# Second attention's bias rows split on 64 partitions and laid out by DMA; its decay table masked in 16 instructions

## Chip, cores and metric

One Trainium2 chip, all 8 cores. Each pair of cores takes one of the four sequences; the even core of a pair gives the output of the first five tiles of 128 tokens, the odd core that of the other three, for which it needs all eight in the first block. The metric is the device time of the slowest core, in microseconds (us), from the launch to the last store. The cores exchange nothing.

## The reference, cut to what matters

```
x  = L0_attn_x                                     # (4, 1024, 128)
xn = layernorm(x)
x  = x + L0_attn(xn) + L0_ffn(xn)                  # softmax attention, 16 heads of 8; linear with 6-bit block quantization
xn = layernorm(x)
x  = x + L1_attn(xn) + L1_ffn(xn)

def L1_attn(x):                                    # 16 heads of 64
    q, k, v = silu(x @ Wq), silu(x @ Wk), silu(x @ Wv)   # q, k then l2-normalized per head
    g    = sigmoid(x @ Wf - dt_bias)               # dt_bias: 1024 values
    beta = sigmoid(x @ Wb)
    A    = exp(-exp(A_log))                        # one decay per head
    for t: o_t = (q_t @ state) * g_t ; state = A * state + beta_t * outer(k_t, v_t)
    gate = sigmoid(x @ Wg + bg)                    # bg: 1024 values
    return (rmsnorm(o) * norm_w * gate) @ Wo

def L1_ffn(x): 6 layers of (windowed softmax attention + gelu feed-forward), each with a residual
```

The recurrence is computed in chunks of 128 tokens: within a chunk, query t sees key j < t with the weight A^(t-1-j). That table of 128 x 128 per head is `Dec`: exp of a distance, times a mask that is 1 where j < t and else 0 (`before`). The distance is clipped at 0, so the mask is what makes the upper part zero.

## The kernel before

The program has four blocks, one after the other, with a barrier of all engines between them: `l0_phase` (first attention and the quantized linear), `l1_attn_phase` (the decayed attention), `l1_ffn_phase` (six layers, the longest) and `store_phase`. Within a block each engine runs its own list of instructions in the order written, and semaphores tie the lists together. Where code depends on the core's part, `by_plan` branches; even cores run 5 query tiles in `l0_phase`, odd cores 8.

**l0_phase.** DVE normalizes the 8 tiles of tokens (`norm`, L736), and for each tile turns the projected q, k, v into bf16 parts (`parts`, L743). Then, for each query tile of 128 tokens and each of 16 heads, PE makes scores (`half_scores`, L591), DVE takes their row maximum (`maximum`, L798, reading PSUM), PE recomputes the scores with the maximum taken off (`exponents`, L603), ACT takes exp (L493) and PE multiplies by the values (`values`, L616). Once a tile DVE joins the 16 maxima and writes them as bf16 parts into `Qtok` (`add_maxima`, L805 to L811); PE can't turn that tile's queries before (L552). In the tile after, DVE divides (L816, L817), adds the residual (`residual`: L824, L826, L827) and normalizes for the next block (`norm2`: L712 to L729), in small pieces between the maxima.

**POOL in l0_phase** (L338). It clears buffers (L352 clears `Qtok`), quantizes the weight (`quantize`, 15 instructions of 128x128, L205 to L221, each awaited before the next by `ch.do`), waits for `u_ready`, and quantizes the 8 token tiles in 120 such instructions. Then come the steps that the change touches. It waits for `t_set`, which ACT raises once its `tables` (L437 to L446) have filled `Dec`, and multiplies all 128x2048 elements of `Dec` by the mask in one instruction (L373). Then it prepares the bias rows of `l1_attn_phase`. There PE adds a bias to a projection by one more matmul of 96 rows of ones with `bparts` (L1064), a tile of 96 partitions that is zero but on partitions 0, 32 and 64, which hold the bias as three bf16 parts whose sum has float32's precision. Partitions 0, 32 and 64 are filled so: both bias vectors of 1024 are loaded into `brow` broadcast to 96 partitions (L185, L186); the first is negated (L377); `ones` and `bparts` are set (L378, L379); and for each of 2 vectors and 3 parts the row is cast to bf16 on all 96 partitions (L382), the one row wanted is copied to `bparts` (L383), and the part is subtracted from `brow` (L384). `bparts` lies in memory of `Wo[:, 1]`, which is free until the last block, so the trace prints it as `Wo`; the temporary `btmp` lies in `W1` and prints as `W`; `Dec` prints as `Wqkv`. After it POOL copies the normalized tiles to `XA` as ACT finishes each (L391).

**SP in l0_phase** issues the loads of this block, and then by `load_later` (L178) all those of the later ones: 17 that count on `attn1_in` (the last is `rev`), then those of the last block up to its first layer's weights. Nothing else stands on its queue until the last block.

Of the kernel before, what the change touches and what calls it, by code (L numbers as in the profile page):

```python
# [17 lines left out]
BF16 = mybir.dt.bfloat16  # L18
I32 = mybir.dt.int32
ALU = mybir.AluOpType  # L20
# [4 lines left out]
P = 128  # L25
B, T, C = 4, 1024, 128
NT = T // P
HEADS = 16
# [16 lines left out]
INNER = HEADS * D1  # L45
# [55 lines left out]


ATTN1_IN = 16 * 17
FFN_IN = 16 * 7
AW, FW = 16 * 2, 16 * 3

# [71 lines left out]
def load_later(sp, io, keep):  # L178

    load = lambda dst, src: sp.dma_start(dst, src).then_inc(keep["attn1_in"], 16)  # L180
    for k, n in enumerate(("Wq", "Wk", "Wv", "Wf", "Wg")):
        load(keep["W5"][:, k, :], io["L1_attn_" + n])
    load(keep["wb"][:], io["L1_attn_Wb"])
    load(keep["wo1"][:], io["L1_attn_Wo"].rearrange("(c p) n -> p c n", p=P))
    load(keep["brow"][:, 0, :], io["L1_attn_dt_bias"].partition_broadcast(96))  # L185
    load(keep["brow"][:, 1, :], io["L1_attn_bg"].partition_broadcast(96))  # L186
    load(keep["alog"][:], io["L1_attn_A_log"].partition_broadcast(P))
    load(keep["alogF"][0:D1, :], io["A_log_pairs"][0].partition_broadcast(D1))
    load(keep["alogF"][D1:P, :], io["A_log_pairs"][1].partition_broadcast(D1))
    load(keep["nw"][:], io["L1_attn_norm_w"].partition_broadcast(P))  # L190
    for n in ("dist", "before", "trow", "rev"):
        load(keep[n][:], io[n])
    for k in keep["rot"]:
        sp.dma_start(keep["rot"][k][:], io[k]).then_inc(keep["ffn_in"], 16)
    for n in ("mask", "ffn_cols"):
        sp.dma_start(keep[n][:], io[n]).then_inc(keep["ffn_in"], 16)
    sp.dma_start(keep["qk_scales"][:].rearrange("p l d -> p (l d)"),
                 io["qk_scales"].partition_broadcast(P)).then_inc(keep["ffn_in"], 16)
    load_attn_weights(sp, io, keep, 0)
    load_ffn_weights(sp, io, keep, 0)  # L200
# [39 lines left out]
def l0_phase(nc, io, keep):  # L240
# [3 lines left out]
    with ExitStack() as ctx:  # L244
        sem = lambda n: ctx.enter_context(nc.semaphore(n))
# [63 lines left out]
        s = {n: sem("l0_" + n) for n in names}  # L309
# [10 lines left out]
        def _(sp):  # L320
# [9 lines left out]
            sp.dma_start(fbias[:], io["L0_ffn_bias"].partition_broadcast(P)).then_inc(s["w_in"], 16)  # L330
            sp.dma_start(X[:, 1:NT, :], tiles_of_x[:, 1:NT, :]).then_inc(s["x_rest"], 16)
            load_later(sp, io, keep)

        W_IN = 16 * 10

# [3 lines left out]
        def _(pool):  # L339
# [8 lines left out]
            for x in (XA, XB):  # L348
# [9 lines left out]
            ch = Chain(pool, s["p_chain"])  # L358
# [2 lines left out]
            quantize(pool, ch, blocks(u[:, NT]), wide(mx6[:, NT]), blocks(wdq[:]), blocks(ua[:]), blocks(ug[:]))\  # L361
                .then_inc(s["w_quant"], 1)
            pool.wait_ge(s["w_quant"], 1)
            pool.wait_ge(s["u_ready"], 1)
            for i in range(NT):
                quantize(pool, ch, blocks(u[:, i]), wide(mx6[:, i]), blocks(u[:, i]), blocks(ua[:]), blocks(ug[:]))\
# [3 lines left out]

            pool.wait_ge(s["t_set"], 1)
            dec = keep["Dec"].rearrange("p a c t -> p (a c) t")
            pool.tensor_tensor(dec, dec, keep["before"][:].unsqueeze(1).broadcast_to([P, HEADS, P]), ALU.mult)\  # L373
                .then_inc(s["t_set"], 1)

            brow, bparts, btmp = keep["brow"], keep["bparts"], keep["btmp"]
            ch.do(pool.tensor_scalar(brow[:, 0, :], brow[:, 0, :], -1.0, None, ALU.mult))  # L377
            ch.do(pool.memset(keep["ones"][:], 1.0))  # L378
            ch.do(pool.memset(bparts, 0.0))  # L379
            for k in range(2):  # L380
                for r in (0, 32, 64):
                    ch.do(pool.tensor_copy(btmp, brow[:, k, :]))  # L382
                    ch.do(pool.tensor_copy(bparts[r:r + 1, k, :], btmp[r:r + 1]))  # L383
                    ch.do(pool.tensor_tensor(brow[:, k, :], brow[:, k, :], btmp, ALU.subtract))  # L384

            def follow(plan):

# [493 lines left out]
def l1_attn_phase(nc, io, keep):  # L881
# [3 lines left out]
    with ExitStack() as ctx:  # L885
        sem = lambda n: ctx.enter_context(nc.semaphore(n))
# [3 lines left out]
        bparts, ones, Dec, decT, A128, kdec = (keep[n] for n in ("bparts", "ones", "Dec", "decT", "A128", "kdec"))  # L890
# [31 lines left out]
        s = {n: sem("l1_" + n) for n in names}  # L922
# [8 lines left out]
        def _(pool):  # L931
            pool.wait_ge(w_in, ATTN1_IN)

# [116 lines left out]
        @block.tensor  # L1050
        def _(pe):
            pe.wait_ge(w_in, ATTN1_IN)

            def follow(plan):
                none, outs, shift = counts(plan)
# [958 lines left out]
def build(nc, io):  # L2014
    with ExitStack() as ctx:
        sb = lambda n, s, d=F32: ctx.enter_context(nc.sbuf_tensor(n, s, d))
        sem = lambda n: ctx.enter_context(nc.semaphore(n))
# [18 lines left out]

            "part": sb("part", [1, 1], I32), "part_in": sem("part_in"),

            "attn1_in": sem("attn1_in"), "ffn_in": sem("ffn_in"),
            "aw_in": [sem("aw_in0"), sem("aw_in1")], "fw_in": [sem("fw_in0"), sem("fw_in1")],  # L2040
        }

# [1 line left out]
        keep["decT"] = keep["Wqkv"][:, 1, 2 * INNER:3 * INNER].rearrange("p (c t) -> p c t", t=P)  # L2044
        rows = lambda x: x.bitcast(BF16)[0:96]
        keep["bparts"] = rows(keep["Wo"][:, 1].rearrange("p c n -> p (c n)")).rearrange("p (b n) -> p b n", b=2)
        keep["btmp"] = rows(keep["W1"][:, 1])[:, 0:INNER]
        with ExitStack() as inner:
            early = lambda n, s, d=F32: inner.enter_context(nc.sbuf_tensor(n, s, d))
            keep["XN"] = early("XN", [P, NT, P])  # L2050
            keep["W5"], keep["wb"], keep["wo1"] = early("W5", [P, 5, INNER]), early("wb", [P, HEADS]), early("wo1", [P, NCH, C])
            keep["brow"] = early("brow1", [96, 2, INNER])
            l0_phase(nc, io, keep)
            l1_attn_phase(nc, io, keep)
        l1_ffn_phase(nc, io, keep)
# [85 lines left out]
```

## Time and profile before

| | us |
|---|---|
| median of 3 runs (lowest, highest) | 1121.65 (1119.51, 1124.53) |
| the profiled execution, its own time | 1120.52 |
| its span on the slowest cores (0 and 3) | 1118.7 |
| spans of cores 0 to 7 | 1118.7, 1118.1, 1116.2, 1118.7, 1112.7, 1112.9, 1113.3, 1116.0 |
| busy on core 3: PE, DVE, ACT, POOL | 900.7, 884.1, 617.9, 388.0 |
| mean granted clock, core 0, core 3 | 0.946, 0.939 |

The span runs from the first to the last instruction of a core; the execution's own time is 1.8 us longer. Busy shares are averages over four blocks with different limits; the rows further down are all from `l0_phase`, which is over between 250 and 259 us on an even core and lasts longer on an odd one. A granted clock of 1 is 2.4 GHz for PE, 0.5 is 1.2 GHz. Unless said otherwise, times are of core 3, counted from the start of its span.

### The profile page before, as it was taken

How to read it: one execution, taken by the hardware profiler on the slowest of the kernel's cores; microseconds unless marked ns; L12 is line 12 of the kernel's file. 1: busy time of each engine (PE TensorE's matmuls, PEld its weight loads, DVE VectorE, ACT ScalarE, POOL GpSimd, SP SyncE). 2: the span in 40 equal slices, each digit the busy share in tenths (PEclk: the TensorE clock that was granted, in tenths of full speed). 3: DMA queues.
4: the chain of work that ended last, by engine and by line, in shares of the span. 5: the costliest groups of instructions: out<-in, count | busy, mean ns of one | idle time of the engine just before them, and what ended most of it. 6: DMA issues, size and time to landing. Idle time of an engine off the chain costs nothing. (4 is left out here: it accounts for less than half of the span.)

```text
span 1118.7 us, 24277 instructions; the slowest of 8 cores (1112.7 to 1118.7 us)
## 1 busy us (share of the span) xinstructions
PE 900.7 (81%) x9467; PEld 585.6 (52%) x9467; DVE 884.1 (79%) x1762; ACT 617.9 (55%) x1034; POOL 388.0 (35%) x653
## 2 busy tenths in 40 slices
PE   2678757777888846798998999898898989898973
PEld 1315535563566633455565656556565656555562
DVE  7987697623987755889888998898889888988952
ACT  1745535565555303465666666656656666665651
POOL 6088970002222126423423332343243233323410
PEclk9999868897999976999999999999999999999995
DMA  7500000000000021121134114311421242121110
GB/s 191 136 1 2 2 1 2 2 3 2 1 1 1 1 92 42 39 68 48 39 93 116 40 39 124 86 39 41 135 72 39 58 133 58 40 72 44 39 40 16
DMA packets 37811, 55.81 MB, mean 50 GB/s; under 512 B 7024, under 2 KB 19822, under 8 KB 36910
## 3 DMA queue, kind: packets, MB, share of 16 engines
q1 hardware_dynamic: 30918, 43.56, 15.6%
q10 hardware_dynamic: 6760, 10.48, 2.9%
q8 instruction: 83, 1.36, 0.5%
q14 instruction: 50, 0.41, 0.1%
HBM read 22.23 MB, written 0.33 MB: 20 GB/s over the span
## 5 line engine op out<-in xcount | busy, mean ns | idle before, releaser
L1617 PE MATMUL PR<-Wqkv,XA 128*128 128x512 f32 x360 | 196.5, 632 | 50.5 <-DVE t2q L1810 30.1
L1431 POOL TENSOR_TENSOR qc<-qc,t2q 128x512 f32<-128x512 f32 x60 | 75.1, 1273 | 327.7 <-DVE t2q L1810 327.7
L798 DVE TENSOR_REDUCE mxh<-pS 128x1 f32<-128x512 f32 x144 | 91.2, 682 | 33.1 <-PE pS L591 30.5
L1617 PEld LDWEIGHTS PR<-Wqkv,XA 128*128 128x128 f32 x360 | 55.1, 193 | 113.2 <-issue 99.2
L493 ACT ACTIVATE PT<-pE 128x1024 f32<-128x1024 f32 x80 | 79.7, 1026 | 32.3 <-PE pE L603 32.2
L1519 ACT ACTIVATE kT<-PS 64x512 f32<-64x512 f32 x120 | 71.0, 592 | 34.4 <-PE PS L1633 33.5
L1529 ACT ACTIVATE E<-E 128x512 f32<-128x512 f32 x60 | 37.8, 630 | 84.8 <-DVE E L1874 84.8
L1809 DVE TENSOR_TENSOR qc<-PR,t_cos_q 128x512 f32<-128x512 f32 x60 | 41.5, 691 | 47.8 <-PE PR L1617 25.9
L1431 POOL TENSOR_TENSOR kc<-kc,t2k 128x512 f32<-128x512 f32 x60 | 75.1, 1273 | 7.8 <-POOL rr L1452 7.8
L1489 ACT ACTIVATE sqb<-PR 128x512 f32<-128x512 f32 x60 | 32.6, 595 | 81.0 <-PE PR L1617 81.0
L1714 PE MATMUL PF<-xnT,W 128*128 128x128 f32 x360 | 57.8, 299 | 14.3 <-ACT G L1545 10.1
L1688 PE MATMUL PO<-V,TP 128*32 128x128 f32 x1920 | 64.9, 276 | 1.1 <-issue 1.1
L1659 PE MATMUL PS<-kT,qT 128*32 128x128 f32 x1920 | 64.9, 276 | 0.0
L1688 PEld LDWEIGHTS PO<-V,TP 128*32 128x32 f32 x1920 | 48.8, 109 | 28.3 <-issue 28.3
L603 PE MATMUL pE<-qTe,kT 64*128 64x128 bf16 x640 | 60.9, 240 | 2.7 <-ACT PT L493 2.1
L1699 PE MATMUL PM<-oT,Wo 128*128 128x128 f32 x480 | 61.5, 281 | 1.2 <-DVE xm L1839 1.2
L1659 PEld LDWEIGHTS PS<-kT,qT 128*32 128x32 f32 x1920 | 48.8, 109 | 25.5 <-issue 25.5
L1699 PEld LDWEIGHTS PM<-oT,Wo 128*128 128x128 f32 x480 | 55.8, 191 | 7.2 <-issue 5.8
L1714 PEld LDWEIGHTS PF<-xnT,W 128*128 128x128 f32 x360 | 44.1, 184 | 28.5 <-ACT G L1545 17.4
L1062 PE MATMUL PB<-W,XN 128*128 128x512 f32 x100 | 53.4, 639 | 6.1 <-ACT fs L976 2.7
L616 PE MATMUL pO<-PT,Vaug 128*9 128x128 f32 x1280 | 49.3, 305 | 0.0
L1873 DVE TENSOR_REDUCE mx<-PS 128x8 f32<-128x512 f32 x60 | 41.1, 685 | 7.5 <-DVE rr L128 6.4
(286 smaller groups left out, 2248.0 us busy)
## 6 DMA issues: line engine op xcount, KB each, us to landing
V<-V SPq DMA_DIRECT2D x180, 128.0 KB, 2.4
V<-V SPq DMA_DIRECT2D x120, 64.0 KB, 2.1
Wqkv<-in_L_ffn_Wqkv ACTq DMA_DIRECT2D x4, 1536.0 KB, 6.8
Wqkv<-in_L_ffn_Wqkv SPq DMA_DIRECT2D x2, 1536.0 KB, 9.2
Wo<-in_L_ffn_Wo ACTq DMA_DIRECT2D x4, 512.0 KB, 9.7
W<-in_L_ffn_W ACTq DMA_DIRECT2D x4, 341.0 KB
Wo<-in_L_ffn_Wo SPq DMA_DIRECT2D x2, 512.0 KB, 10.4
W<-in_L_ffn_W SPq DMA_DIRECT2D x2, 341.0 KB
```

The source lines that it names most:

```text
L493: act.activation(PT[:, (n * HEADS + h) % RING], pE[:, h % 2], ACT.Exp, scale=SCALE0)\
L603: mm = pe.matmul(pE[:, h % 2, j, :], kT[r, h // 2, j * P:j * P + P], qTe[r, h // 2, :], start=True, stop=True)
L616: mm = pe.matmul(pO[r:r + D0 + 1, q, :], Vaug[:, j, h, :], PT[:, (n * HEADS + h) % RING, j, :], start=(j == 0), stop=(j == NT - 1), skip_g ...
L798: dve.tensor_reduce(mxh[:, h, a:a + 1], bank[:, a, :], AX_X, ALU.max).then_inc(s["max_done"], 1)
L1062: mm = pe.matmul(bank[:, a, :], XN[:, n, :], W5[:, k, r], start=True, stop=(bias is None))
L1431: ins = pool.tensor_tensor(dst, dst, halves(t2[:])[:, :, e, :], ALU.add)
L1519: ins = act.activation(kT[r, a, 4 * h:4 * h + 4, WINDOW + P * u:WINDOW + P * u + P], chunks(PS[r, h, :]), ACT.Copy)
L1617: pe.matmul(PR[:, h, :], tile(XA, n), Wqkv[:, l % 2, c:c + 512], start=True, stop=True)\
L1659: mm = pe.matmul(PS[r:r + WINDOW, g, (c % 4) * P:(c % 4) * P + P], qT[:, c, r:r + WINDOW], kT[:, :, c, k:k + D1], start=False, stop=(c % 4 ...
L1688: mm = pe.matmul(PO[r:r + WINDOW, (c % 4) * P:(c % 4) * P + P], TP[:, c, r:r + WINDOW], V2[:, i[n] % 2, w, :, c, :], start=True, stop=True ...
L1699: mm = pe.matmul(yA, Wo[:, steps[n][0] % 2, c, :], oT[:, c, :], start=(c == 0), stop=(c == NCH - 1))
L1714: mm = pe.matmul(fwide[0:w, k, :], W1[:, steps[m][0] % 2, first + c:first + c + w], xnT[:], start=True, stop=True)
```

## The change

The two bias vectors are loaded once, each as 64 partitions of 16 elements, instead of broadcast to 96 partitions. POOL splits both at once, in six instructions on 64 partitions (L376 to L380 of the changed kernel), into `bsplit`, and does it between the quantization of the weight and that of the tokens, for which it now waits there for `attn1_in`. SP waits for the split and then writes the 6 parts by 6 DMAs of 2 KB from 64 partitions into the rows 0, 32 and 64 of `bparts`; PE waits for them at the head of `l1_attn_phase`. `ones` and `bparts` are set just ahead of the split. The mask of `Dec` is applied in 16 instructions of 128x128, one a head, instead of one of 128x2048. The temporary is gone.

```diff
--- before.py
+++ after.py
@@ -101,6 +101,9 @@
 
 
 ATTN1_IN = 16 * 17
+
+BROWS = 64
+B_ROWS = 16 * 6
 FFN_IN = 16 * 7
 AW, FW = 16 * 2, 16 * 3
 
@@ -182,8 +185,8 @@
         load(keep["W5"][:, k, :], io["L1_attn_" + n])
     load(keep["wb"][:], io["L1_attn_Wb"])
     load(keep["wo1"][:], io["L1_attn_Wo"].rearrange("(c p) n -> p c n", p=P))
-    load(keep["brow"][:, 0, :], io["L1_attn_dt_bias"].partition_broadcast(96))
-    load(keep["brow"][:, 1, :], io["L1_attn_bg"].partition_broadcast(96))
+    for k, n in enumerate(("L1_attn_dt_bias", "L1_attn_bg")):
+        load(keep["brow"][:, k, :], io[n].rearrange("(p j) -> p j", p=BROWS))
     load(keep["alog"][:], io["L1_attn_A_log"].partition_broadcast(P))
     load(keep["alogF"][0:D1, :], io["A_log_pairs"][0].partition_broadcast(D1))
     load(keep["alogF"][D1:P, :], io["A_log_pairs"][1].partition_broadcast(D1))
@@ -330,6 +333,11 @@
             sp.dma_start(fbias[:], io["L0_ffn_bias"].partition_broadcast(P)).then_inc(s["w_in"], 16)
             sp.dma_start(X[:, 1:NT, :], tiles_of_x[:, 1:NT, :]).then_inc(s["x_rest"], 16)
             load_later(sp, io, keep)
+            sp.wait_ge(keep["b_split"], 1)
+            for m in range(3):
+                for k in range(2):
+                    sp.dma_start(keep["bparts"][32 * m:32 * m + 1, k, :].rearrange("o (p j) -> o p j", p=BROWS),
+                                 keep["bsplit"][:, m, k, :]).then_inc(keep["b_rows"], 16)
 
         W_IN = 16 * 10
 
@@ -361,6 +369,16 @@
             quantize(pool, ch, blocks(u[:, NT]), wide(mx6[:, NT]), blocks(wdq[:]), blocks(ua[:]), blocks(ug[:]))\
                 .then_inc(s["w_quant"], 1)
             pool.wait_ge(s["w_quant"], 1)
+            ch.do(pool.memset(keep["ones"][:], 1.0))
+            ch.do(pool.memset(keep["bparts"], 0.0))
+            brow, bsplit = keep["brow"], keep["bsplit"]
+            pool.wait_ge(keep["attn1_in"], ATTN1_IN)
+            ch.do(pool.tensor_scalar(brow[:, 0, :], brow[:, 0, :], -1.0, None, ALU.mult))
+            for m in range(3):
+                ch.do(pool.tensor_copy(bsplit[:, m], brow[:]))
+                if m < 2:
+                    ch.do(pool.tensor_tensor(brow[:], brow[:], bsplit[:, m], ALU.subtract))
+            pool.sem_inc(keep["b_split"], 1)
             pool.wait_ge(s["u_ready"], 1)
             for i in range(NT):
                 quantize(pool, ch, blocks(u[:, i]), wide(mx6[:, i]), blocks(u[:, i]), blocks(ua[:]), blocks(ug[:]))\
@@ -370,18 +388,10 @@
 
             pool.wait_ge(s["t_set"], 1)
             dec = keep["Dec"].rearrange("p a c t -> p (a c) t")
-            pool.tensor_tensor(dec, dec, keep["before"][:].unsqueeze(1).broadcast_to([P, HEADS, P]), ALU.mult)\
-                .then_inc(s["t_set"], 1)
-
-            brow, bparts, btmp = keep["brow"], keep["bparts"], keep["btmp"]
-            ch.do(pool.tensor_scalar(brow[:, 0, :], brow[:, 0, :], -1.0, None, ALU.mult))
-            ch.do(pool.memset(keep["ones"][:], 1.0))
-            ch.do(pool.memset(bparts, 0.0))
-            for k in range(2):
-                for r in (0, 32, 64):
-                    ch.do(pool.tensor_copy(btmp, brow[:, k, :]))
-                    ch.do(pool.tensor_copy(bparts[r:r + 1, k, :], btmp[r:r + 1]))
-                    ch.do(pool.tensor_tensor(brow[:, k, :], brow[:, k, :], btmp, ALU.subtract))
+            for h in range(HEADS):
+                ins = pool.tensor_tensor(dec[:, h], dec[:, h], keep["before"][:], ALU.mult)
+            ins.then_inc(s["t_set"], 1)
+            pool.wait_ge(s["t_set"], 2)
 
             def follow(plan):
 
@@ -1050,6 +1060,7 @@
         @block.tensor
         def _(pe):
             pe.wait_ge(w_in, ATTN1_IN)
+            pe.wait_ge(keep["b_rows"], B_ROWS)
 
             def follow(plan):
                 none, outs, shift = counts(plan)
@@ -2036,7 +2047,7 @@
 
             "part": sb("part", [1, 1], I32), "part_in": sem("part_in"),
 
-            "attn1_in": sem("attn1_in"), "ffn_in": sem("ffn_in"),
+            "attn1_in": sem("attn1_in"), "b_split": sem("b_split"), "b_rows": sem("b_rows"), "ffn_in": sem("ffn_in"),
             "aw_in": [sem("aw_in0"), sem("aw_in1")], "fw_in": [sem("fw_in0"), sem("fw_in1")],
         }
 
@@ -2044,12 +2055,12 @@
         keep["decT"] = keep["Wqkv"][:, 1, 2 * INNER:3 * INNER].rearrange("p (c t) -> p c t", t=P)
         rows = lambda x: x.bitcast(BF16)[0:96]
         keep["bparts"] = rows(keep["Wo"][:, 1].rearrange("p c n -> p (c n)")).rearrange("p (b n) -> p b n", b=2)
-        keep["btmp"] = rows(keep["W1"][:, 1])[:, 0:INNER]
         with ExitStack() as inner:
             early = lambda n, s, d=F32: inner.enter_context(nc.sbuf_tensor(n, s, d))
             keep["XN"] = early("XN", [P, NT, P])
             keep["W5"], keep["wb"], keep["wo1"] = early("W5", [P, 5, INNER]), early("wb", [P, HEADS]), early("wo1", [P, NCH, C])
-            keep["brow"] = early("brow1", [96, 2, INNER])
+            keep["brow"] = early("brow1", [BROWS, 2, INNER // BROWS])
+            keep["bsplit"] = early("bsplit1", [BROWS, 3, 2, INNER // BROWS], BF16)
             l0_phase(nc, io, keep)
             l1_attn_phase(nc, io, keep)
         l1_ffn_phase(nc, io, keep)
```

POOL's order after the weight's quantization, before (the first two rows are the end of the weight's, the others the start of the tokens'):

```order
L220 TENSOR_TENSOR ua<-ua,u 128x128
L221 TENSOR_TENSOR wdq<-ua,mx 128x128
L205 TENSOR_TENSOR ua<-u 128x128
L206 TENSOR_SCALAR ug<-ua 128x128
L207 TENSOR_SCALAR ua<-ua 128x128
```

and now:

```order
L223 TENSOR_TENSOR ua<-ua,u 128x128
L224 TENSOR_TENSOR wdq<-ua,mx 128x128
L372 MEMSET ones 96x128
L373 MEMSET Wo 96x2048
L376 TENSOR_SCALAR brow<-brow 64x16
L378 CAST bsplit<-brow 64x32
L380 TENSOR_TENSOR brow<-brow,bsplit 64x32
L378 CAST bsplit<-brow 64x32
L380 TENSOR_TENSOR brow<-brow,bsplit 64x32
L378 CAST bsplit<-brow 64x32
L208 TENSOR_TENSOR ua<-u 128x128
L209 TENSOR_SCALAR ug<-ua 128x128
```

Eight instructions stand between the two quantizations that did not before; the third to the eighth come behind a wait for `attn1_in`.

POOL's order after the last instruction of the tokens' quantization, before:

```order
L221 TENSOR_TENSOR u<-ua,mx 128x128
L373 TENSOR_TENSOR Wqkv<-Wqkv,before 128x2048
L377 TENSOR_SCALAR brow<-brow 96x1024
L378 MEMSET ones 96x128
L379 MEMSET Wo 96x2048
L382 CAST W<-brow 96x1024
L383 COPY Wo<-W 1x1024
L384 TENSOR_TENSOR brow<-brow,W 96x1024
```

(the three last rows stand there five more times), and now:

```order
L223 TENSOR_TENSOR ua<-ua,u 128x128
L224 TENSOR_TENSOR u<-ua,mx 128x128
L392 TENSOR_TENSOR Wqkv<-Wqkv,before 128x128 x16
L95 TENSOR_LOAD part
L95 ISA x2
L96 COMPARE_AND_BRANCH
```

From the last quantization to the reading of the core's part there were 22 instructions, and now there are the 16 small ones.

SP's order at the end of the loads, before:

```order
L167 DMA Wo<-in_L_ffn_Wo 128x8x128
L173 DMA W<-in_L_ffn_W 128x682
L174 DMA W<-in_L_ffn_W 128x2x128
L175 DMA W<-in_L_ffn_W 85x128
L244 UNCONDITIONAL_BRANCH
L1384 UNCONDITIONAL_BRANCH
```

and now:

```order
L170 DMA Wo<-in_L_ffn_Wo 128x8x128
L176 DMA W<-in_L_ffn_W 128x682
L177 DMA W<-in_L_ffn_W 128x2x128
L178 DMA W<-in_L_ffn_W 85x128
L339 DMA Wo<-bsplit 1x64x16 x6
L247 UNCONDITIONAL_BRANCH
L1395 UNCONDITIONAL_BRANCH
L95 TENSOR_LOAD part
```

The six new DMAs stand behind all loads of the block and ahead of nothing but the barrier.

## Rows read from the trace of the kernel before

**Rows 1.** The page, its first line: the span and the spread of the eight cores.
```profile
span 1118.7 us, 24277 instructions; the slowest of 8 cores (1112.7 to 1118.7 us)
```

**Rows 2.** Busy time by stretch, core 3, between starts of L805; us are the stretch's length.
```profile
core 3: us, PE busy (x) PEld busy (x) DVE busy (x) ACT busy (x) POOL busy (x), PEclk, DMA share, GB/s
110.80:143.78 32.98, 23.67 (x455) 16.70 (x447) 24.98 (x45) 19.61 (x23) 29.91 (x39) 0.95 0.01 2
143.78:187.37 43.59, 28.09 (x439) 18.91 (x439) 33.95 (x59) 17.74 (x21) 18.71 (x13) 0.77 0.01 1
187.37:220.30 32.93, 25.10 (x444) 17.29 (x443) 24.70 (x58) 18.76 (x23) 0.00 (x0) 0.90 0.01 2
220.30:251.31 31.01, 22.58 (x444) 15.84 (x443) 24.62 (x58) 18.67 (x23) 0.00 (x0) 1.00 0.01 2
```

**Rows 3.** The same view, core 0.
```profile
106.63:142.92 36.29, 26.38 (x455) 18.24 (x447) 25.57 (x45) 19.73 (x23) 32.72 (x45) 0.86 0.01 2
142.92:185.07 42.15, 27.13 (x439) 17.96 (x439) 33.75 (x58) 17.73 (x21) 19.29 (x15) 0.76 0.01 2
185.07:219.04 33.97, 26.77 (x451) 18.43 (x450) 24.70 (x59) 19.24 (x24) 0.58 (x2) 0.85 0.01 2
```

**Rows 4.** Timeline, DVE, core 3, POOL busy: start us, us, instruction.
```profile
139.70 1.69 DVE L826 TENSOR_TENSOR xn<-xn,X 128x128 f32<-128x128 f32 x1
...
142.46 1.29 DVE L798 TENSOR_REDUCE mxh<-pS 128x1 f32<-128x512 f32 x2
143.78 0.19 DVE L805 TENSOR_REDUCE mx<-mxh 128x16 f32<-128x32 f32 x1
...
147.99 2.14 DVE L810 TENSOR_TENSOR m<-m,Qtok 128x16 f32<-128x16 f32 x1
...
151.13 1.28 DVE L798 TENSOR_REDUCE mxh<-pS 128x1 f32<-128x512 f32 x2
```

**Rows 5.** Timeline, DVE, core 3, one tile later, POOL idle.
```profile
184.97 0.29 DVE L826 TENSOR_TENSOR xn<-xn,X 128x128 f32<-128x128 f32 x1
185.30 0.23 DVE L827 COPY X<-xn 128x128 f32<-128x128 f32 x1
...
187.37 0.19 DVE L805 TENSOR_REDUCE mx<-mxh 128x16 f32<-128x32 f32 x1
...
188.80 1.28 DVE L798 TENSOR_REDUCE mxh<-pS 128x1 f32<-128x512 f32 x2
```

**Rows 6.** Timeline, POOL, core 3: the block that the change takes apart.
```profile
127.34 4.52 POOL L373 TENSOR_TENSOR Wqkv<-Wqkv,before 128x2048 f32<-128x2048 f32 x1
...
135.04 1.80 POOL L379 MEMSET Wo<- 96x2048 bf16 x1
...
161.21 2.12 POOL L384 TENSOR_TENSOR brow<-brow,W 96x1024 f32<-96x1024 f32 x1
```

**Rows 7.** Timeline, PE, core 3, the matmul after the longest wait.
```profile
151.87 0.61 PE L591 MATMUL pS<-kT,Ktok 64*128 64x512 bf16 x1 [7.67 <-DVE mxh L798]
```

**Rows 8.** Timeline, core 3, the first memset of POOL that DVE meets.
```profile
3.76 6.93 POOL L352 MEMSET Qtok<- 128x8192 bf16 x1
...
4.62 0.16 DVE L142 TENSOR_TENSOR nt<-rs 128x1 f32<-128x1 f32 x1
...
5.58 5.18 DVE L729 TENSOR_SCALAR xn<-X,mv,rs 128x128 f32<-128x128 f32 x1
```

**Rows 9.** Timeline, core 3: POOL, DVE, SP and ACT where moved steps will lie.
```profile
22.89 0.41 POOL L221 TENSOR_TENSOR wdq<-ua,mx 128x128 f32<-128x128 f32 x1
...
24.76 1.88 DVE L729 TENSOR_SCALAR xn<-X,mv,rs 128x128 f32<-128x128 f32 x7
...
29.59 0.43 SPq L180 DMA_DIRECT2D rev<-in_rev  x1
...
58.17 0.40 POOL L205 TENSOR_TENSOR ua<-u 128x128 f32<-128x128 f32 x1 [34.87 <-DVE u L229]
...
58.90 0.21 ACT L437 ACTIVATE neA<-alog 128x16 f32<-128x16 f32 x1 [0.19 <-issue]
```

## The prediction

> **What bounds the kernel now.** I first read the page's first line [rows 1]: the cores end within 6 us of each other, so a gain must come on all of them. Everything the change touches lies in the first attention, so the share of busy time over the span says little; I asked for the stretches between two starts of L805, which DVE runs once per tile. They should be alike, since each holds one tile of the same work. They are not [rows 2]: on core 3 the four take 32.98, 43.59, 32.93 and 31.01 us. The long one has 33.95 us of busy DVE for 59 instructions, where the next two have 24.70 and 24.62 us for 58. PE's busy time hardly differs, and its granted clock is 0.77 there against 0.90 and 1.00. Core 0 shows the same [rows 3]: 36.29, 42.15 and 33.97 us, with 33.75 us of busy DVE in the long one. What sets the long stretch apart is POOL: 18.71 us busy in it on core 3, none in the two after it.
>
> The timeline says which DVE instructions grow. From the start of L805 to the next row maximum (L798) it takes 151.13 - 143.78 = 7.35 us while POOL splits the bias rows [rows 4], and 188.80 - 187.37 = 1.43 us a tile later [rows 5]. L810, a subtraction of 16 columns, takes 2.14 us, which is the length of POOL's L384 of 2.12 us [rows 6]. The residual's L826 takes 1.69 us instead of 0.29. The maxima themselves, which read PSUM, keep their 1.28 us a pair in both. So a DVE instruction that works on SBUF waits until the POOL instruction that is running has ended. And PE waits with it: it has no queries to turn before L811, and sits idle for 7.67 us [rows 7]. The bound in this stretch is DVE, lengthened by POOL; the clock falls behind PE's idle time and PE starts the next work slower.
>
> **What is removed.** POOL's work from 127.34 to 161.21 + 2.12 = 163.33 us [rows 6] shrinks to the mask alone. The stalls in it, on core 3:
> - the residual, from L826 to the next maximum: 142.46 - 139.70 = 2.76 us [rows 4], against 185.53 - 184.97 = 0.56 us to L827's end [rows 5]: 2.2 us;
> - the long stretch: 33.95 - 24.66 = 9.3 us of DVE [rows 2], of which the 5.9 us of L805 to L811 (7.35 - 1.43) are one part and the normalization's stalls the other.
>
> That is 11.5 us. A second way to the number takes the stretches: both disturbed ones less twice an undisturbed one. Core 3: 32.98 + 43.59 - (32.93 + 31.01) = 12.6 us [rows 2]. Core 0: 36.29 + 42.15 - 2 x 33.97 = 10.5 us [rows 3]. These hold what the clock adds or gives back. I take 11.0 us on the slowest cores. Its lower end, if only L805 to L811 were on the path, is 5.9 us; its upper end is 12.6 us.
>
> **What is added ahead of the tokens' quantization.** The weight's quantization ends at 22.89 + 0.41 = 23.3 us [rows 9]; `ones` and then the memset of `bparts`, 1.80 us [rows 6], will run until some 25.4 us. In that time DVE runs the square roots of seven tiles and comes to L729 at 24.76 us [rows 9], on the path of every later step of the projections. A memset of POOL can hold DVE up: L729 took 5.18 us beside the memset of `Qtok`, and ended with it [rows 8]. So the cost is between 0 and 1.8 us. L142, a product of two SBUF operands, took its usual 0.16 us beside the same memset [rows 8], so not every instruction is caught; the tensor_scalar ones from some 24.1 us on are. I take 1.3 us. The Trainium skill, SBUF — State Buffer, section Who interferes with whom, has that rule: DVE and GpSimd share one pair of ports that is held for a whole instruction, a copy or tensor_scalar in a two-port mode meets any GpSimd instruction, a tensor_tensor with both inputs in SBUF only one that reads. By this rule the trace agrees, and it speaks against this part of the change: the same lock is now taken in a stage where DVE has no slack. A version in which the memset caught all DVE work would cost 1.8, this one 1.3.
>
> The split: six instructions on 64 partitions of at most 32 columns, at some 35 us, when the loads on `attn1_in` are there (SP issues the last, `rev`, at 29.59 us [rows 9]). No row shows this shape. From above, each is below the 0.40 us of a 128x128 tensor_tensor [rows 9]; from below it costs DVE nothing, where it falls beside an instruction that it doesn't catch. Six times 0 to 0.40 us is 0 to 2.4 us on a DVE that is busy with the projections; these are a quarter as wide as the row's, so I take 0.4 us. If one of them could help I see no way how.
>
> The wait for `attn1_in` now stands ahead of 120 quantizing instructions. POOL used to sit idle until 58.17 us there, waiting for DVE [rows 9]. ACT, which waits for the same semaphore ahead of L437, starts it at 58.90 us with no idle time from a DMA. Between 35 and 58 us the wait costs nothing; that cover is gone if the loads land after 58 us, and then the quantization moves, which PE first needs only for tile 0 some 70 us later.
>
> **The mask.** 16 instructions of 0.40 us are 6.4 us where one took 4.52 us [rows 6, 9]. They start at some 129 us and end by 136 us; the first DVE instruction behind them that can be caught is L826 at 139.70 plus the 1.7 us that all has moved. Nothing else waits before the second attention. Cost 0; should they come late, DVE loses at most 0.4 us for each that it meets, where the one long instruction held it 4.52 us.
>
> **The DMAs.** Two loads shrink from broadcasts to 4 KB each; no engine waits for them alone. The six small DMAs come behind SP's last load, with no other work of SP behind them before the next block. PE needs them when the second attention begins, after 219 us at the least [rows 3]. Cost 0, gain 0.
>
> **The sum.** 11.0 - 1.3 - 0.4 = 9.3 us. The profiled execution's own time is 1120.52 us, 1.82 over its span, so it would be 1111.2. It lies 1.13 us under the median of the runs shown; for a median I say 1112.3 us. No later stage gives anything back by what I read: the cores don't wait for each other, and each block begins when the one before has ended.
>
> **The rivals.**
> 1. *The stalls were cover.* PE or ACT would have set those stretches anyway, the gain is nothing and the new stalls stay. For it: PE is 28.09 us busy in the long stretch, more than the 25.10 after it. Against it: PE's 7.67 us of idle time end with DVE [rows 7]. It decides if the stretches don't get shorter; price 1.7 us up to 1.8 + 2.4 = 4.2 us: 1121.65 + 1.7 to 4.2, so 1123.4 to 1125.9, slower than before.
> 2. *The clock takes part of it.* PE's clock was granted at 0.85 to 0.90 in undisturbed stretches too [rows 2, 3], and a PE that idles less could be held lower. If both stretches ended up like core 0's 36.29 us at 0.86: 78.44 - 72.58 = 5.9, less 1.7: 4.2 us, so 1117.5.
> 3. *More is gained than the stalls.* All stretches take the 31.01 us that core 3 has at full clock: 76.57 - 62.02 = 14.6 on core 3, 78.44 - 62.02 = 16.4 on core 0, less 1.7: about 13 us, so 1108.7.
> 4. *The change doesn't do what it says.* POOL's remaining work still meets DVE in that stretch, because everything slipped. The mask would have to start 4 us later than I have it; then a few of the 16 cost 0.4 us each, some 2 us: 1114.
>
> **How the numbers follow.** About 0.5%, 5.6 us, is what a measurement of this kernel can tell from no change. My forecast has 0.66, rival 1 0.07, rival 2 0.13, rival 3 0.10, rival 4 0.04. Faster by over 0.5% (below 1116.0) are the forecast, rivals 3 and 4 and a small part of rival 2: 0.82. Within 0.5% are most of rival 2 and of rival 1: 0.14. Slower by over 0.5% (above 1127.3) takes rival 1 with costs past its bound: 0.04. The range goes from 1107.5, below rival 3, to 1118, past rival 2; left out are rival 1 and the far ends.
>
> **What the profile after would show.** Right: the stretch of the second tile between two L805 as long as its neighbours, with some 25 us of busy DVE; L805 to L811 in 1.4 us; no wait of PE over 3 us there; POOL free from some 136 us; L729 behind the memset 1 us longer than now; `u_ready` some 1.7 us later. Wrong: the stretches shorter and the end not; DVE's instructions in the projections (28 to 55 us) each longer by more than some tenths; PE waiting for the new DMAs at the head of the second attention; POOL still idle past 58 us in front of the split.

## The result and the profile after

| | before | changed |
|---|---|---|
| median, us (lowest to highest) | 1122.44 (1119.51 to 1124.53), 4 runs | 1109.22 (1108.47 to 1111.58), 4 runs |
| ratio, 95% interval | | 0.9888 (0.9859 to 0.9916) |
| the same, two more series | | 0.9901 (0.9885 to 0.9918), 0.9899 (0.9878 to 0.9920) |
| profiled execution, us | 1120.52 | 1111.58 |
| slowest span (cores 0 to 7) | 1118.7 | 1109.7 (1106.1, 1108.2, 1105.2, 1109.7, 1106.3, 1104.3, 1104.4, 1104.9) |

Faster by about 1%, or some 11 us; 1109.2 us lies in the range of 1107.5 to 1118.0 and 3.1 us under the number forecast. On the profiled executions it is 8.9 us. Some executions, of the kernel before and of several others, fall into a slower state at a lower granted clock: medians are over all executions of a series, ratios and their intervals leave those out.

The page after: its first line and its busy times.

```profile
span 1109.7 us, 24828 instructions; the slowest of 8 cores (1104.3 to 1109.7 us)
...
PE 879.5 (79%) x9825; PEld 567.3 (51%) x9825; DVE 849.5 (77%) x1791; ACT 607.6 (55%) x995; POOL 335.1 (30%) x610
```

The stretches between two starts of the instruction that begins a tile's joining of maxima (L815 now, L805 before), core 3; they answer to [rows 2].

```profile
113.26:143.46 30.20, 22.21 (x452) 15.78 (x443) 22.51 (x45) 18.49 (x22) 20.55 (x45) 1.00 0.01 3
143.46:176.66 33.20, 25.33 (x444) 17.45 (x443) 24.71 (x59) 18.68 (x23) 0.00 (x0) 0.90 0.01 1
176.66:211.13 34.47, 26.65 (x444) 18.27 (x443) 24.71 (x59) 18.78 (x23) 0.00 (x0) 0.85 0.01 2
```

And core 0, to [rows 3]:

```profile
109.64:141.14 31.50, 23.46 (x451) 16.48 (x443) 23.04 (x45) 18.48 (x22) 23.55 (x51) 0.95 0.01 2
141.14:172.54 31.40, 23.58 (x444) 16.50 (x443) 24.61 (x58) 18.76 (x23) 0.57 (x2) 0.95 0.01 2
172.54:204.00 31.46, 23.98 (x451) 16.66 (x450) 24.62 (x59) 19.22 (x24) 0.57 (x2) 0.95 0.01 2
```

The long stretch is gone: 33.20 us with 24.71 us of busy DVE on core 3, 31.40 with 24.61 on core 0. In these rows and the rows before, the granted clock is 0.76 and 0.77 in the two long stretches and 0.85 to 1.00 in all others. The timeline of DVE there, core 3, to [rows 4]:

```profile
141.07 0.29 DVE L836 TENSOR_TENSOR xn<-xn,X 128x128 f32<-128x128 f32 x1
141.39 0.23 DVE L837 COPY X<-xn 128x128 f32<-128x128 f32 x1
...
143.46 0.19 DVE L815 TENSOR_REDUCE mx<-mxh 128x16 f32<-128x32 f32 x1
...
144.59 0.18 DVE L820 TENSOR_TENSOR m<-m,Qtok 128x16 f32<-128x16 f32 x1
...
144.89 1.28 DVE L808 TENSOR_REDUCE mxh<-pS 128x1 f32<-128x512 f32 x2
```

The residual takes 0.29 us, L820 0.18 us instead of 2.14, and from the first joining instruction to the next maximum it is 1.43 us instead of 7.35. PE's wait there, to [rows 7], is one row of its timeline:

```profile
145.63 0.39 PE L601 MATMUL pS<-kT,Ktok 64*128 64x512 bf16 x1 [1.27 <-DVE mxh L808]
```

1.27 us where it had been 7.67. At the other end of the block, POOL and then DVE, core 3, where the steps have been moved to:

```profile
24.81 1.80 POOL L373 MEMSET Wo<- 96x2048 bf16 x1
26.71 0.27 POOL L376 TENSOR_SCALAR brow<-brow 64x16 f32<-64x16 f32 x1
...
28.22 0.20 POOL L378 CAST bsplit<-brow 64x32 bf16<-64x32 f32 x1
60.42 0.40 POOL L208 TENSOR_TENSOR ua<-u 128x128 f32<-128x128 f32 x1 [32.00 <-DVE u L232]
...
129.60 6.65 POOL L392 TENSOR_TENSOR Wqkv<-Wqkv,before 128x128 f32<-128x128 f32 x16
```

```profile
25.15 0.17 DVE L146 TENSOR_TENSOR nt<-nt,ve 128x7 f32<-128x7 f32 x1
25.35 1.29 DVE L147 TENSOR_SCALAR np<-nt 128x7 f32<-128x7 f32 x1
26.68 0.17 DVE L148 TENSOR_TENSOR np<-np,nt 128x7 f32<-128x7 f32 x1
```

The memset of `bparts` holds up L147, a tensor_scalar of 7 columns, for 1.29 us, while L146 just ahead of it, a product of two SBUF operands that also lies beside the memset, takes its 0.17. On this core the split starts without any wait, at 26.71 us, and is over in 1.7 us. On the eight cores it starts between 26.1 and 32.6 us, on core 7 after a wait for the last load:

```profile
32.57 0.52 POOL L376 TENSOR_SCALAR brow<-brow 64x16 f32<-64x16 f32 x1 [6.58 <-DMA rev<-in_rev]
```

The tokens' quantization begins on core 3 at 60.42 us, 2.25 us later than before [rows 9]: 1.2 us of that is the memset's, and the rest a later arrival of the first loads in this execution (DVE starts behind them at 14.10 us, before at 12.90), which differs by some 4 us from core to core and run to run. POOL is done at 129.60 + 6.65 = 136.3 us, before the residual at 141.07; on the eight cores it is done 2.4 to 8.5 us before DVE's residual.

To set these beside each other on all eight cores I took three lengths from each trace: from DVE's instruction that follows the first loads (L788 now, L778 before; the numbers differ by a few in the other kernels) to the sum of tile 1's q, k, v with its bias (L756, L746 before); the first and the second disturbed stretch; and from the first loads to the first instruction of the second attention. Means over eight cores, and over the four even and four odd ones for the last:

| run | loads to tile 1 | first stretch | second | both | to second attention, even, odd | median, us | ratio (interval) |
|---|---|---|---|---|---|---|---|
| before | 14.74 | 33.19 | 41.92 | 75.11 | 241.7, 338.4 | 1122.44 | 1 |
| changed, first series | 15.92 | 31.56 | 32.47 | 64.03 | 230.9, 328.2 | 1109.22 | 0.9888 (0.9859 to 0.9916) |
| changed, second series | 15.95 | 32.18 | 31.98 | 64.16 | 230.6, 328.1 | 1110.90 | 0.9901 (0.9885 to 0.9918) |
| changed, third series | 15.94 | 31.89 | 31.91 | 63.80 | 231.1, 325.9 | 1109.70 | 0.9899 (0.9878 to 0.9920) |
| mask alone | 14.80 | 31.72 | 41.26 | 72.98 | 238.3, 337.2 | 1119.85 | 0.9982 (0.9971 to 0.9992) |
| bias rows alone | 15.94 | 31.91 | 31.76 | 63.67 | 229.8, 327.8 | 1109.87 | 0.9890 (0.9874 to 0.9906) |
| memsets early | 14.72 | 30.94 | 32.06 | 63.00 | 228.9, 325.9 | 1109.15 | 0.9878 (0.9860 to 0.9896) |
| memsets early, again | 14.62 | 31.38 | 32.02 | 63.40 | 229.0, 326.6 | 1112.58 | 0.9911 (0.9891 to 0.9930) |
| memset twice | 17.05 | 31.13 | 31.64 | 62.77 | 230.7, 327.5 | 1110.82 | 0.9902 (0.9886 to 0.9918) |
| dead, long | 15.94 | 34.41 | 44.84 | 79.25 | 245.4, 343.1 | 1127.00 | 1.0048 (1.0029 to 1.0066) |
| dead, memsets | 15.92 | 32.27 | 37.15 | 69.42 | 235.1, 334.4 | 1116.39 | 0.9959 (0.9933 to 0.9985) |
| dead, short | 15.93 | 31.67 | 32.79 | 64.46 | 232.8, 326.1 | 1114.68 | 0.9919 (0.9894 to 0.9944) |
| loads back | 15.96 | 31.11 | 32.34 | 63.45 | 230.2, 328.4 | 1111.03 | 0.9897 (0.9877 to 0.9917) |

A ratio is taken against the kernel before on the same chip, so series are compared by ratios, 1 thousandth being 1.1 us. In every row, what the two stretches gain less what the first length has grown by is, within 3 us, what the ratio says of the end.

### The profile page after: what moved, and what is told of

It is laid out like the page before. It is cut to its first block and busy times, and to the rows that moved or that the text cites. A ratio compares the mean times of both kernels' runs of the same rounds, so it can differ in the third digit from the quotient of the medians.

```text
span 1109.7 us, 24828 instructions; the slowest of 8 cores (1104.3 to 1109.7 us)
## 1 busy us (share of the span) xinstructions
PE 879.5 (79%) x9825; PEld 567.3 (51%) x9825; DVE 849.5 (77%) x1791; ACT 607.6 (55%) x995; POOL 335.1 (30%) x610
## 3 DMA queue, kind: packets, MB, share of 16 engines
q1 hardware_dynamic: 28358, 38.46, 13.7%
## 5 line engine op out<-in xcount | busy, mean ns | idle before, releaser
L1628 PE MATMUL PR<-Wqkv,XA 128*128 128x512 f32 x320 | 177.8, 644 | 46.3 <-DVE t2q L1821 25.9
L808 DVE TENSOR_REDUCE mxh<-pS 128x1 f32<-128x512 f32 x240 | 151.6, 683 | 55.0 <-PE pS L601 49.0
L503 ACT ACTIVATE PT<-pE 128x1024 f32<-128x1024 f32 x128 | 127.3, 1027 | 38.1 <-PE pE L613 38.1
L613 PE MATMUL pE<-qTe,kT 64*128 64x128 bf16 x1024 | 94.2, 232 | 3.8 <-ACT PT L503 2.7
L626 PE MATMUL pO<-PT,Vaug 128*9 128x128 f32 x2048 | 74.9, 293 | 0.0
L601 PE MATMUL pS<-kT,Ktok 64*128 64x512 bf16 x128 | 53.3, 449 | 18.7 <-DVE mxh L808 18.1
L613 PEld LDWEIGHTS pE<-qTe,kT 64*128 64x128 bf16 x1024 | 62.3, 101 | 11.2 <-ACT PT L503 8.7
L1725 PE MATMUL PF<-xnT,W 128*128 128x128 f32 (+1 forms) x312 | 51.1, 303 | 14.9 <-ACT G L1556 10.5
L601 PE MATMUL pS<-kT,qTm 64*128 64x512 bf16 x112 | 44.4, 435 | 21.2 <-DVE mxh L808 15.0
L626 PEld LDWEIGHTS pO<-PT,Vaug 128*9 128x9 f32 x2048 | 52.8, 95 | 9.9 <-issue 2.2
```

What stands on the lines that cost most here:

```text
L503: act.activation(PT[:, (n * HEADS + h) % RING], pE[:, h % 2], ACT.Exp, scale=SCALE0)\
L601: pe.matmul(bank[:, a, :], twoQ[n % 2][r, h // 2, :], kT[r, h // 2, a * 512:a * 512 + 512], start=True, stop=True).then_inc(s["s_ready"], 1)
L613: mm = pe.matmul(pE[:, h % 2, j, :], kT[r, h // 2, j * P:j * P + P], qTe[r, h // 2, :], start=True, stop=True)
L626: mm = pe.matmul(pO[r:r + D0 + 1, q, :], Vaug[:, j, h, :], PT[:, (n * HEADS + h) % RING, j, :], start=(j == 0), stop=(j == NT - 1), skip_g ...
L808: dve.tensor_reduce(mxh[:, h, a:a + 1], bank[:, a, :], AX_X, ALU.max).then_inc(s["max_done"], 1)
L1628: pe.matmul(PR[:, h, :], tile(XA, n), Wqkv[:, l % 2, c:c + 512], start=True, stop=True)\
```

## The experiments

**The changed kernel again**, to have its ratio closer and beside the first experiments.

> The changed kernel as it is. Theory (POOL's long instructions held DVE up; a moved memset costs 1.1 us): the profiled runs give 8.9 to 9.7 us of gain, so a ratio near 0.992 to 0.991 of the kernel before. Rival (something else gains 3 us more, as the first medians, 13.2 us apart, would have it): 0.988.

0.9901: the 9.9 thousandths are 11.1 us, with 9.2 to 12.9 in the interval. That is between the 0.991 of the theory, which the interval of 0.9885 to 0.9918 holds, and the rival's 0.988, which it does not. The 13.2 us between the first two medians were on the high side, and the forecast of 9.3 lies at the low side.

**The mask alone.**

```diff
-pool.tensor_tensor(dec, dec, keep["before"][:].unsqueeze(1).broadcast_to([P, HEADS, P]), ALU.mult)
+for h in range(HEADS):
+    ins = pool.tensor_tensor(dec[:, h], dec[:, h], keep["before"][:], ALU.mult)
```

(in the kernel before; cut here: the semaphore of the last one, and POOL's wait for it)

> Kernel before, only the mask in 16 instructions. Theory: the one long mask (4.52 us) met no DVE instruction that reads SBUF alone, so 0 us (within 1.5 us), and POOL's block ends some 2 us later; the stretch of the second tile stays 41 to 44 us. Rival (the small instructions are what gained): 1110 to 1115 us.

0.9982 (0.9971 to 0.9992): 2 us faster, more than the 1.5 us allowed. The second stretch is 39.7 to 43.6 us, where 41 to 44 was expected: three of the eight cores lie under it. The first shrinks from 33.19 to 31.72. The timeline of POOL and DVE on core 3 says why:

```profile
128.21 6.67 POOL L374 TENSOR_TENSOR Wqkv<-Wqkv,before 128x128 f32<-128x128 f32 x16
...
138.06 1.80 POOL L381 MEMSET Wo<- 96x2048 bf16 x1
139.93 1.03 POOL L384 CAST W<-brow 96x1024 bf16<-96x1024 f32 x1
...
142.14 2.12 POOL L386 TENSOR_TENSOR brow<-brow,W 96x1024 f32<-96x1024 f32 x1
```

```profile
139.68 0.29 DVE L828 TENSOR_TENSOR xn<-xn,X 128x128 f32<-128x128 f32 x1
140.01 1.04 DVE L829 COPY X<-xn 128x128 f32<-128x128 f32 x1
```

16 small instructions take 6.67 us where one took 4.52, so all behind them comes some 2 us later, and the residual at 139.68 us falls beside the memset instead of the subtraction of 2.12 us. It takes 0.29 us, not 1.69; the copy behind it waits for the cast, 1.04 us. So the edit shifts the bias block against DVE, and its long subtraction misses the residual. On the other cores it is the same: that instruction takes its 0.29 us on seven of the eight, where in the kernel before it took 0.37 to 2.05 us on six. That the small instructions themselves let DVE through is not what was gained: the one long mask had held up nothing. The DVE instructions that ran beside it, L816 and L817, read PSUM and took their usual 0.25 and 0.29 us.

**The bias rows alone.**

```diff
-for h in range(HEADS):
-    ins = pool.tensor_tensor(dec[:, h], dec[:, h], keep["before"][:], ALU.mult)
-ins.then_inc(s["t_set"], 1)
+pool.tensor_tensor(dec, dec, keep["before"][:].unsqueeze(1).broadcast_to([P, HEADS, P]), ALU.mult)\
+    .then_inc(s["t_set"], 1)
```

(in the changed kernel)

> The changed kernel with the mask in one instruction again. Theory: all of the gain is here, within 1 us of the changed kernel. Rival (half of the gain is the mask's): 1115 us or more.

0.9890 beside 0.9901 for the whole change on the same chip, each inside the other's interval. The whole gain is in the bias rows; with them moved, the form of the mask is worth nothing that can be told. The bias rows were moved and made small at once, and no run takes these two apart.

**A dead block in the old place, in three forms.** Behind the mask of the changed kernel POOL does some 28 us of work whose result nobody reads ("dead"). Each form is a kernel of its own, with one of these three loops:

```diff
+for _ in range(13):                                                # long
+    ch.do(pool.tensor_tensor(keep["dead"][:], keep["W5"][0:96, 0, :], keep["W5"][0:96, 1, :], ALU.subtract))
+for _ in range(15):                                                # memsets, 96x2048 bf16
+    ch.do(pool.memset(keep["dead"][:], 0.0))
+for _ in range(57):                                                # short
+    ch.do(pool.tensor_tensor(keep["dead"][:], keep["W5"][0:96, 0, 0:P], keep["W5"][0:96, 1, 0:P], ALU.subtract))
```

> The changed kernel and, behind the mask, 13 dead POOL subtractions of 96x1024 (2.1 us each, 28 us in all) from two SBUF operands. Theory: DVE's SBUF instructions wait for them again, the stretch of the second tile goes back to 41 to 44 us and nearly the whole gain is lost: 9 to 11 us slower than the changed kernel. Rival (the gain came from the loads or the order, not from POOL's block): 0 to 2 us slower.

> As before, but the 28 us are 15 memsets of 96x2048 bf16 (1.8 us each) that read nothing. Theory (with the rule on reading): casts, copies and tensor_scalar on DVE wait, tensor_tensor with two SBUF inputs doesn't: L820 stays at 0.18 us, L817 and L819 grow to 1 us or more; about half of the loss, 4 to 7 us. Rival (any POOL instruction holds any DVE instruction on SBUF): as much as with the subtractions.

> The same 28 us of POOL in 57 subtractions of 96x128 (0.4 us each). Theory (the hold lasts one instruction): each DVE instruction on SBUF loses at most 0.4 us, 0.2 on average over some 15 of them: 2 to 4 us slower than the changed kernel. Rival (what counts is how long POOL is busy): 9 to 11 us slower.

The long form gives all back and more: 1.0048, which is 14.7 thousandths or 16 us over the changed kernel, against 9 to 11 expected; the second stretch is 44.8 us on the mean, against 41 to 44. POOL and DVE on core 3:

```profile
136.40 32.18 POOL L396 TENSOR_TENSOR dead<-W 96x1024 f32<-96x1024 f32 x13
```

```profile
143.94 2.40 DVE L839 COPY X<-xn 128x128 f32<-128x128 f32 x1
...
147.93 0.82 DVE L818 TENSOR_SCALAR m<-mx 128x16 f32<-128x16 f32 x1
...
149.02 2.24 DVE L820 TENSOR_TENSOR m<-m,Qtok 128x16 f32<-128x16 f32 x1
151.30 0.21 DVE L821 CAST Qtok<-m 128x16 bf16<-128x16 f32 x1
151.54 2.19 DVE L822 TENSOR_TENSOR m<-m,Qtok 128x16 f32<-128x16 f32 x1
...
158.94 2.26 DVE L141 SCALAR_TENSOR_TENSOR rs<-nt,rs 128x1 f32<-128x1 f32 x1
```

A DVE instruction beside these subtractions takes up to 2.40 us. The dead subtractions are longer than the old ones by themselves: the first two of core 3 take 2.42 us each, with nothing of DVE beside them but row maxima that read PSUM, where L384 took 2.12. And the old block had a cast and a copy of 1.03 us for each subtraction, so a DVE instruction often met a short one. I had sized the dead block as if it were the old one; the two stretches have grown by 15 us, from 64.0 to 79.25. How much of that is the mix and how much the longer subtraction no run separates.

The memsets keep POOL busy for 27.8 us on core 3 and cost less than half: 0.9959, 5.8 thousandths or 6.5 us over the changed kernel, within the 4 to 7 expected. DVE on core 3:

```profile
144.14 1.60 DVE L818 TENSOR_SCALAR m<-mx 128x16 f32<-128x16 f32 x1
145.78 1.85 DVE L819 CAST Qtok<-m 128x16 bf16<-128x16 f32 x1
147.67 0.18 DVE L820 TENSOR_TENSOR m<-m,Qtok 128x16 f32<-128x16 f32 x1
147.89 1.60 DVE L821 CAST Qtok<-m 128x16 bf16<-128x16 f32 x1
149.53 0.19 DVE L822 TENSOR_TENSOR m<-m,Qtok 128x16 f32<-128x16 f32 x1
149.75 1.60 DVE L823 CAST Qtok<-m 128x16 bf16<-128x16 f32 x1
```

The casts and the tensor_scalar take 1.60 to 1.85 us, the two subtractions their usual 0.18 and 0.19. Beside POOL's long subtractions these same two took 2.24 and 2.19 us. The two runs agree with the rule quoted in the prediction from the Trainium skill, SBUF — State Buffer, Who interferes with whom: a tensor_tensor with both inputs in SBUF meets only a GpSimd instruction that reads SBUF, a copy or tensor_scalar in a two-port mode meets whatever GpSimd does. It is so on all eight cores: beside the memsets no tensor_tensor is held up (L820 and L822 0.18 to 0.19 us, L838 0.29), and L821 and L823, casts, take 1.60 us on each.

Some DVE instructions on SBUF were held up by neither form: L817, a tensor_reduce (0.19 us), L724 of the batch statistics (at most 0.33 us) and the tensor_scalar instructions of one column, as L147 (0.15 us, beside a subtraction of 2.4 us too).

The short form keeps POOL busy as long and gives 0.9919 (0.9894 to 0.9944): 2 us over the changed kernel's 0.9901, which the interval doesn't tell from nothing. POOL and the second of the subtractions, core 3:

```profile
136.34 30.40 POOL L396 TENSOR_TENSOR dead<-W 96x128 f32<-96x128 f32 x57
```

```profile
145.68 0.30 DVE L822 TENSOR_TENSOR m<-m,Qtok 128x16 f32<-128x16 f32 x1
```

In the traces the two stretches are 64.46 us against 64.0, and most of the DVE instructions that are held up take 0.1 to 0.3 us more. So what counts is not how long POOL is busy, but how long the one instruction is that DVE meets, and what it reads.

**The broadcast loads back**, to see whether less traffic had a part.

```diff
+for k, n in enumerate(("L1_attn_dt_bias", "L1_attn_bg")):
+    load(keep["dead"][:, k, :], io[n].partition_broadcast(96))
```

(the small loads stay, and the split waits for all 19 loads)

> The changed kernel and the two broadcast loads of 384 KB each into a dead tile, in their old place. Theory: no engine waits for them, within 1 us of the changed kernel; the split starts some 3 to 6 us later, in DVE's projections. Rival (less traffic gave the gain past 9 us): 2 to 4 us slower.

0.9897 (0.9877 to 0.9917): no difference. POOL on core 3:

```profile
31.47 0.27 POOL L378 TENSOR_SCALAR brow<-brow 64x16 f32<-64x16 f32 x1 [5.26 <-DMA rev<-in_rev]
...
32.10 0.41 POOL L382 TENSOR_TENSOR brow<-brow,bsplit 64x32 f32<-64x32 f32 x1
```

The split waits 5.26 us for the last load here and meets DVE's projections, where its subtractions take 0.41 us instead of 0.24. But it does so on cores of the changed kernel too, up to 0.44 us: the split starts at 28.8 us on the mean of its eight cores, and here at 30.4, which is less than the 3 to 6 us expected. It costs the end nothing.

**The memset early, and twice.** First the memsets of `ones` and `bparts` ahead of the weight's quantization, where POOL waits for the first loads; then the memset of `bparts` made twice in its place.

```diff
+ch.do(pool.memset(keep["ones"][:], 1.0))
+ch.do(pool.memset(keep["bparts"], 0.0))
 pool.wait_ge(s["w_over"], 1)
 ...                                         # the quantization of the weight
-ch.do(pool.memset(keep["ones"][:], 1.0))
-ch.do(pool.memset(keep["bparts"], 0.0))
```

```diff
 ch.do(pool.memset(keep["bparts"], 0.0))
+ch.do(pool.memset(keep["bparts"], 0.0))
```

> The changed kernel with the memsets of ones and bparts ahead of the weight's quantization, where POOL waits for DVE. Theory: DVE's multiply-add by 0.375 in the normalization of seven tiles (L147) falls from 1.29 to 0.17 us, w_in to the first qkv of tile 1 from 15.9 to 14.8 us on every core, and the time by up to 1.1 us, less what the memset then holds up where w_in is early. Rival (that stall was cover): the stage shortens and the end does not.

> The changed kernel a third time, beside the two below on one chip. By the runs so far a ratio of 0.988 to 0.991 of the kernel before.

> The changed kernel with the memsets early, once more, because its first ratio (0.9878) lay 2.3 thousandths, 2.6 us, under that of the changed kernel (0.9901), where the stall it takes away is 1.1 us. Theory: the step from w_in to the first qkv is 1.1 us shorter on each core and the end follows by 1.1 us, 1 thousandth; the rest was scatter. Rival (there is more in it): 2 thousandths again.

> The changed kernel with the memset of the bias rows made twice in its place in the normalization. Theory: DVE's tensor_scalar instructions (L147, L739) wait for the second one too, w_in to the first qkv grows by 1 to 1.9 us over 15.9, and the split by as much falls into DVE's projections; 1 to 2 us slower. Rival (the stall is cover): the step grows and the end does not.

The step itself follows to the tenth: 14.72 us with the memsets early, 15.92 in the changed kernel and 17.05 with two, against 14.74 before. One memset costs the projections 1.2 us, a second 1.1. DVE with two, core 3: the first catches L147, the second the first normalization.

```profile
23.38 1.29 DVE L147 TENSOR_SCALAR np<-nt 128x7 f32<-128x7 f32 x1
...
25.11 2.81 DVE L740 TENSOR_SCALAR xn<-X,mv,rs 128x128 f32<-128x128 f32 x7
```

With early memsets and early loads something else is caught, on core 3 an instruction of the weight's scales:

```profile
11.56 1.54 DVE L230 TENSOR_SCALAR mx<-mx 128x4 f32<-128x4 f32 x1
```

The stall is not made up for soon: from the first loads to the start of the second tile's joining it is 96.1 us on the mean of the cores before, 97.3 in the changed kernel, 98.2 with two memsets and 96.0 with them early. Whether the end follows is not settled. The early memsets gave 0.9878 and 0.9911, where the changed kernel gave 0.9901 and 0.9899 beside them. The two memsets gave 0.9902, where 1 to 2 us more was expected. Of the length to the second attention 1.6 to 2.2 us are gone on even cores with the memsets early, while on odd cores 2.2 us are gone in one series and 0.7 added in the other; with two memsets nothing is added on even cores (230.7 against 230.6 to 231.1). 1.1 us is a thousandth, and the intervals are 2 wide to either side. No version here is shown to beat the changed kernel.

## The prediction, point by point

- **What bounds the stretch.** Right, and shown by both signs: POOL's work taken out ends the stall, and work put back brings it back. One sentence was too wide: not every DVE instruction on SBUF waits until POOL's has ended. Which ones do depends on what both read and on the form, as the memsets and the long subtractions show. Another was misread: PE's busy time does differ, 28.09 us in the long stretch against 25.10 and 22.58 [rows 2], with the clock at 0.77 against 0.90 and 1.00.
- **What is removed, 11.0 us.** The two stretches are 75.11 us before and 64.03, 64.16 and 63.80 after, on the mean of the cores: 11.1 us. The two ways of working it out had given 10.5 to 12.6. That it fits to 0.1 us is partly luck: on the two cores it was read from, the profiled executions give 13.2 us (core 3) and 15.5 (core 0). Core 0's undisturbed stretch of 33.97 us at a clock of 0.85, from which the 10.5 came, was longer than what followed, 31.4 to 31.5 us at 0.95.
- **The memset, 1.3 us.** 1.2 us on DVE's path. The weighing of the rule against [rows 8] held: of all DVE instructions beside it only a tensor_scalar waited. It was L147, not the normalization behind it that the sign had named: L739 took 1.94 us, L729 before 1.88. That the 1.2 us reach the end is not shown.
- **The split, 0.4 us, at some 35 us.** Both were too high. It started between 26.1 and 32.6 us on the eight cores. The prediction had taken the last load's issue, 29.59 us, from core 3, the latest of the eight (25.1 to 29.6 us), and added some 5 us for its arrival; on core 3 of the changed kernel the issue came at 23.7 us and the split at 26.7. That the smaller loads made it earlier is not shown: in the run with the mask alone, whose loads are those of the kernel before, it came at 22.6 to 27.4 us. What the split costs is below 0.1 us wherever it falls: from the first loads to the start of the tokens' quantization it is 45.2 us before and 46.4 after on the mean of the cores, and the memset's 1.2 is all of that.
- **The mask, 0.** Right in the changed kernel (0.9890 without the small form). Not foreseen was that the same edit alone moves the kernel before by 2 us, by shifting what stands behind it.
- **The DMAs, 0.** Right. The loads put back change nothing, and PE's first projection of the second attention comes 2.8 us after the block's first instruction on even cores and 8.3 to 8.4 us on odd ones, before and after alike.
- **The sum.** 11.1 - 1.2 = 9.9 us by the measured terms, forecast 9.3; to the second attention 10.6 to 11.1 us on even and 10.2 to 12.5 us on odd cores over the three series; ratios give 11.1 us with 9.2 to 12.9 and 11.3 with 9.0 to 13.7. The forecast was low by some 2 us. The terms account for 0.6 us of it, most of it the split's; the rest is smaller than the intervals, and stays open.
- **The rivals.** That the stalls were cover is excluded by the dead block. That the clock takes part of it didn't come: the granted clock in the first two stretches after is 0.90 to 1.00 on cores 0 and 3, against 0.76 to 0.95 before. The third rival, that all stretches take 31.0 us and 13 us are gained, is nearest to the first series: its 1108.7 us lies closer to the measured 1109.2 than the forecast's 1112.3. But the two stretches together are 64.0 us on average, not 62.0, and the later ratios give 11.1 and 11.3 us, with 12.9 and 13.7 as the upper ends of their intervals; it is the stretches more than the ratios that speak against 13. That the rest of POOL's work still meets DVE didn't come: it ended 2.4 us or more ahead, and the residual took 0.29 us on all eight cores.

## To carry to other kernels

An instruction of GpSimd off the critical path can cost the path up to its whole length; look in a tile that takes longer than its neighbours for DVE instructions as long as GpSimd's. Three things let DVE through here: the long mask beside row maxima that read PSUM held up nothing, the split spread over 64 partitions with few columns cost less than 0.1 us, and dead work cut into pieces of 0.45 us cost about 2 us or nothing where the same in long pieces cost 16. A memset held up only copies, casts and tensor_scalar, and of the last none with one column. When a load's arrival matters, read its issue on all cores: here it differs by 4.5 us between them.

## What the runs showed that was not expected

- The dead subtractions of 96x1024 took 2.34 to 2.52 us each over the eight cores, the old ones of the same shape 2.12 to 2.15, and on core 3 the first two, which met nothing of DVE but row maxima, were as long as the others. The old ones write over their first input, the dead ones write a third tile; why they are longer was not tested.
- With nothing removed, 2 us more of POOL work ahead of the block went with a kernel 2 us faster (0.9982).
- A DVE tensor_scalar of one column took 0.15 us beside POOL's memset (L147 at 5.08 us of the changed kernel), while one of 7 columns from the same line of the code waited for a later memset, 1.29 us.
